# A window attention stage with another order of steps, and its mask moved from TensorE to VectorE

## The chip, the cores and the metric

One NeuronCore of a Trainium2 chip runs the whole program. The metric is the device time of one execution in microseconds (us); less is better. TensorE is called PE in the rows, VectorE DVE, ScalarE ACT, GpSimd POOL and SyncE (which starts the DMAs) SP.

## The reference, cut to what matters

Four layers follow one another on x of shape (4, 96, 96, 128): window attention (L0), a grouped 3x3 convolution with batch norm (L1), and two stacks of 1x1, 3x3 and 1x1 convolutions (L2, L3). The change touches the attention alone:

```python
qkv = x.reshape(Bs * H * W, C) @ W_qkv + b_qkv          # C = 128, 8 heads of 16
q, k, v = ...                                            # windows of 64 tokens
q, k = _rope2(q), _rope2(k)
attn = jnp.einsum('bhnd,bhmd->bhnm', q * SCALE, k)
attn = attn + mask                                       # 0 or -inf
attn = jax.nn.softmax(attn, axis=-1)
out = jnp.einsum('bhnm,bhmd->bhnd', attn, v)
out = jnp.roll(out, shift=(4, 4), axis=(1, 2))
out = out @ W_proj + b_proj
```

The mask is 0 where two tokens of a window lie in the same region of the image and -inf elsewhere. With the image's side of 96 only the windows of the last block row hold more than one region.

## The kernel before, in words

x (all four images, 128 channels on 128 partitions) stays in SBUF. `attention_stage` works on it in 4 images of 6 block rows of 6 steps, 144 steps in all. A step is 4 windows of 64 tokens (QUAD = 256 columns), for all 8 heads. A `BlockRow` is `masked` when it is the last of its image (r = 5), so 24 steps are masked.

Every engine runs its own program over the same steps (`all_steps`), with the order written out by hand, and waits on counting semaphores. Three steps are in flight: in step n, TensorE makes the scores of step n, turns the probabilities of step n-1 and projects the inputs of step n+2. In step n (j is the step's place in its block row) the orders are:

- TensorE (`step`, L672): `score(n)` (L618: 16 matmuls into ps_s, and in masked rows 16 more that add -FAR through two tables, L633); `weigh(n-2)` (L647: 32 matmuls of probabilities with v, L654); for j >= 2 `project(row, j-2)` (L665: one 128x384 product of the previous block row's output); `turn_probs(n-1)` (L636: 8 transposes, L641, each four behind POOL's scaling of its half p); `project_in(n+2)` (L590: k, then q, L599); `project_v(n+1)` (L604, L612).
- VectorE (`step`, L538): for both halves p of the scores a reduce_max (L546) and a subtraction (L549); `turn_k(n+2)` (L526, L532); for j >= 2 `add_projection(row, j-2)` (L561, L567 and L570); for both p a sum (L557) and a reciprocal (L559).
- ScalarE (`step`, L487): the exponential of p=0 (L490); `keep_o(n-2)` (L465); `turn_back(n-1)` for both p (L504, copies of 128x512 to at_prob_t, L507); the exponential of p=1; `keep_q(n+2)`; `keep_v(n+1)` (L446, L453); `normalise_x(n+3)`.
- GpSimd (`step`, L420): `rotate_k(n+2)`; the scaling of both halves of the probabilities (L425); `rotate_q(n+2)` (L406 twice, L412).
- SyncE (`spread`): four DMAs that spread k(n+2) over a block-diagonal buffer.

`weigh` waits for the copies that `turn_back` makes, `keep_o` for `weigh`, `project` for the `keep_o` that completes a block row and for the addition of the tile before.

Of the kernel before, what the change touches and what calls it, by code (L numbers as in the profile page):

```python
# [18 lines left out]
ALU = mybir.AluOpType  # L19
# [9 lines left out]
HEADS, HD, WIN = 8, 16, 64  # L29
QUAD = 4 * WIN  # L30
ROW_STEPS = SIDE // 16
STEPS = ROW_STEPS * ROW_STEPS
ROLL = 4
FAR = 3.0e38
# [8 lines left out]
C_ID, C_GAVG = 0, 128  # L43
C_SAME, C_OWN, C_END = 256, 384, 608

T_CQ, T_SQ, T_CK, T_SK, T_IS, T_FAR, T_END = 0, 64, 128, 192, 256, 320, 384


def constants(images):
# [17 lines left out]
def attention_tables():  # L67


    out = np.zeros((P, T_END), np.float32)  # L70
    inv = (1.0 / 10000.0 ** (np.arange(4, dtype=np.float32) / 4)).astype(np.float32)
    c = np.arange(P)
    d = interleaved() % HD
    n = np.arange(WIN)
    pos = np.where((d < 8)[:, None], (n // 8)[None], (n % 8)[None]).astype(np.float32)
    ang = (pos * inv[d % 4][:, None]).astype(np.float32)
    sign = np.where(d % 8 < 4, -1.0, 1.0)[:, None]
    cos, sin = np.cos(ang), np.sin(ang) * sign
    out[:, T_CQ:T_CQ + WIN], out[:, T_SQ:T_SQ + WIN] = cos * HD ** -0.5, sin * HD ** -0.5
    out[:, T_CK:T_CK + WIN], out[:, T_SK:T_SK + WIN] = cos, sin  # L80

    region = np.array([0, 0, 0, 0, 1, 1, 2, 2])[n // 8]
    of = (c % WIN)[:, None]
    out[:, T_IS:T_IS + WIN] = region[None] == of
    out[:, T_FAR:T_FAR + WIN] = np.where((region[None] != of) & (of < 3), -FAR, 0.0)
    return out


# [216 lines left out]
def attention_stage(sh, weights, x_dram):  # L305
    nc, B = sh.nc, sh.images
    with ExitStack() as ctx:
# [21 lines left out]
        s = {n: sh.sem(f"at_{n}") for n in (  # L329
            "bv_done", "b_out", "zeroed", "xn", "v", "k",  # L330
            "qk", "k_turned", "q_kept", "q_turned",
            "q_r", "k_r", "v_bd", "scores", "top", "shifted", "exped", "summed", "inv",
            "normed", "turned", "copied", "pv", "o_buf", "projected", "added",
            "counted", "x_stored")}
        kbd_in = [sh.sem(f"at_kbd_in{i}") for i in range(2)]
# [97 lines left out]
        @block.scalar  # L433
        def _(act):
            act.wait_ge(s["zeroed"], 3)
            act.sem_inc(s["copied"], 2)
            act.sem_inc(s["o_buf"], 1)

            def normalise_x(q, i, image, col):
                wait(act, s["qk"], q - 1)  # L440
                wait(act, s["v"], q - 1)
                nc.scalar.activation(xn[i][:, :], sh.x[:, bass.ds(col, QUAD)], ACT.Identity,  # L442
                                     scale=sh.gscale[:, bass.ds(image, 1)],
                                     bias=sh.gshift[:, bass.ds(image, 1)]).then_inc(s["xn"], 1)

            def keep_v(q, k):  # L446
                act.wait_ge(s["v"], q + 1)
                if not is_prologue(q):
                    act.wait_ge(s["pv"], q - 1)
                for half in range(2):  # L450
                    rows = slice(WIN * half, WIN * (half + 1))
                    out = v_bd[k][rows, :, :, HD * half:HD * (half + 1)]
                    last = nc.scalar.activation(  # L453
                        out, ps_v[rows, :].rearrange("p (w h d) -> p w h d", w=4, d=HD), ACT.Copy)
                last.then_inc(s["v_bd"], 1)

            def keep_q(q):
                act.wait_ge(s["qk"], q + 1)
                wait(act, s["q_r"], q)
                for m in range(2):  # L460
                    last = nc.scalar.activation(turn[m][:, :], ps_q[:, m * QUAD:(m + 1) * QUAD],  # L461
                                                ACT.Identity, bias=bias[:, m:m + 1])
                last.then_inc(s["q_kept"], 1)

            def keep_o(n, half, j):  # L465

                act.wait_ge(s["pv"], n + 2)
                o = o_buf[half][:, :].rearrange("p (r e c f) -> p r e c f", e=2, c=SIDE // 2, f=2)
                col = (16 * j + ROLL) // 2
                inside = min(8, SIDE // 2 - col)  # L470
                for e in range(2):
                    src = ps_o[:, 2 * WIN * e:2 * WIN * (e + 1)].rearrange("p (f i j) -> p i j f", f=2, j=8)
                    last = nc.scalar.activation(o[:, :, e, col:col + inside, :], src[:, :, 0:inside, :],
                                                ACT.Copy)
                    if inside < 8:
                        last = nc.scalar.activation(o[:, :, e, 0:8 - inside, :], src[:, :, inside:8, :],
                                                    ACT.Copy)
                last.then_inc(s["o_buf"], 1)

            def prologue():  # L480
                for q in range(2):
                    normalise_x(q, q, 0, q * QUAD)
                    keep_q(q)
                keep_v(0, 0)
                normalise_x(2, 0, 0, 2 * QUAD)

            def step(n, j, row):  # L487
                for p in range(2):
                    act.wait_ge(s["shifted"], n * 2 + p + 3)
                    nc.scalar.activation(prob[j % 2][p][:, :, :], prob[j % 2][p][:, :, :],  # L490
                                         ACT.Exp).then_inc(s["exped"], 1)
                    if p == 0:
                        if j == 2 and not row.first:
                            act.wait_ge(s["projected"], row.number * 4 - 3)
                        if n >= 2:
                            keep_o(n - 2, row.half if j >= 2 else 1 - row.half, (j - 2) % ROW_STEPS)
                        if n >= 1:
                            turn_back(n - 1, 0)
                            turn_back(n - 1, 1)
                keep_q(n + 2)  # L500
                keep_v(n + 1, (j + 1) % 3)
                normalise_x(n + 3, (j + 1) % 2, *row.ahead(j, B))

            def turn_back(n, p):  # L504
                act.wait_ge(s["turned"], n * 2 + p + 5)
                act.wait_ge(s["pv"], n + 1)
                nc.scalar.activation(prob_t[p][:, :, :], ps_t[p][:, :].rearrange("p (h n) -> p h n", h=4),  # L507
                                     ACT.Copy).then_inc(s["copied"], 1)

            def tail(row):  # L510
                n = B * STEPS - 1
                keep_o(n - 1, 1, ROW_STEPS - 2)
                for p in range(2):
                    turn_back(n, p)
                keep_o(n, 1, ROW_STEPS - 1)

            all_steps(act, prologue, step, tail)

        @block.vector
        def _(dve):  # L520
# [17 lines left out]
            def step(n, j, row):  # L538
                i = j % 2
                dve.wait_ge(s["scores"], n + 1)  # L540
                for p in range(2):
                    src = ps_s[:, :, QUAD * p:QUAD * (p + 1)].rearrange("p b (h m) -> p b h m", m=WIN)
                    out = prob[i][p][:, :, :].rearrange("p (b h) m -> p b h m", b=2)
                    split = [P, 2, HEADS // 2, WIN]
                    dve.wait_ge(s["turned"], n * 2 + p + 1)
                    nc.vector.reduce_max(top[p][:, :].rearrange("p (b h) -> p b h", b=2), src, AX.X)\  # L546
                        .then_inc(s["top"], 1)
                    dve.wait_ge(s["top"], 2 * n + p + 1)
# [34 lines left out]
        def _(pe):  # L583
# [31 lines left out]
                            start=True, stop=True)  # L615
                last.then_inc(s["v"], 1)

            def score(n, i, masked):  # L618
                pe.wait_ge(s["q_r"], n + 1)
                pe.wait_ge(kbd_in[i], (n - i) * 32 + 64)  # L620
                pe.wait_ge(s["shifted"], n * 2 + 2)
                for wdw in range(4):
                    p = wdw // 2
                    rows = slice(WIN * (wdw % 2), WIN * (wdw % 2 + 1))
                    for half in range(2):
                        heads = slice(P // 2 * half, P // 2 * (half + 1))
                        out = ps_s[rows, half, QUAD * p:QUAD * (p + 1)].rearrange("p (h m) -> p h m", m=WIN)
                        last = nc.tensor.matmul(out, q_r[i][heads, WIN * wdw:WIN * (wdw + 1)],
                                                k_bd[i][heads, :, WIN * wdw:WIN * (wdw + 1)], start=True,
                                                stop=not masked)  # L630
                        if masked:
                            far = tables[heads, T_FAR:T_FAR + WIN].unsqueeze(1).broadcast_to([WIN, HEADS // 2, WIN])
                            last = nc.tensor.matmul(out, tables[heads, T_IS:T_IS + WIN], far, start=False, stop=True)  # L633
                last.then_inc(s["scores"], 1)

            def turn_probs(n, i):  # L636
# [33 lines left out]
                                 start=True, stop=True).then_inc(s["projected"], 1)  # L670

            def step(n, j, row):  # L672
                score(n, j % 2, row.masked)
                if n >= 2:
                    weigh(n - 2, (j + 1) % 3)
                if j >= 2 and not row.first:
                    project(row, j - 2)
                if n >= 1:
                    turn_probs(n - 1, (j + 1) % 2)
                project_in(n + 2, j % 2)  # L680
                project_v(n + 1, (j + 1) % 2)

            def tail(row):
                n = B * STEPS - 1
                weigh(n - 1, 1)
                turn_probs(n, 1)
                weigh(n, 2)
                for i in range(4):
# [1096 lines left out]
```

## Time and profile before

| | |
|---|---|
| median of 3 runs | 2286.87 us (2285.83 to 2287.92) |
| the profiled execution's own time | 2286.87 us |
| its span, from the first to the last instruction | 2285.1 us |
| TensorE busy | 2013.6 us (88%) |
| VectorE busy | 1645.6 us (72%) |
| ScalarE busy | 1179.8 us (52%) |
| GpSimd busy | 1049.7 us (46%) |
| attention stage, first reduce_max to the last addition | from 98.8 to 1032.8 us |

A row of the timeline has the start of an instruction or of a run of equal ones (in us from the span's start), its duration, the engine, the line of the kernel, the operation and its tiles, and in brackets how long the engine was idle before it and what ended that. A row of the windows has the stretch, its length, then the busy us (and the number of instructions) of PE, PE's weight loads (PEld), DVE, ACT and POOL, then TensorE's granted clock as a share of its full speed, the DMA engines' busy share and GB/s. A busy share says how much of the time an engine worked, not whether the end of the program waited for it.

### The profile page before, as it was taken

How to read it: one execution, taken by the hardware profiler on the slowest of the kernel's cores; microseconds unless marked ns; L12 is line 12 of the kernel's file. 1: busy time of each engine (PE TensorE's matmuls, PEld its weight loads, DVE VectorE, ACT ScalarE, POOL GpSimd, SP SyncE). 2: the span in 40 equal slices, each digit the busy share in tenths (PEclk: the TensorE clock that was granted, in tenths of full speed). 3: DMA queues.
4: the chain of work that ended last, by engine and by line, in shares of the span. 5: the costliest groups of instructions: out<-in, count | busy, mean ns of one | idle time of the engine just before them, and what ended most of it. 6: DMA issues, size and time to landing. Idle time of an engine off the chain costs nothing. (4 is left out here: it accounts for less than half of the span.)

```text
span 2285.1 us, 72910 instructions
## 1 busy us (share of the span) xinstructions
PE 2013.6 (88%) x29714; PEld 1108.6 (49%) x29714; DVE 1645.6 (72%) x3434; ACT 1179.8 (52%) x2577; POOL 1049.7 (46%) x1228
## 2 busy tenths in 40 slices
PE   5699999999999998987997389889999989999996
PEld 4466565556555655564564133333444433333332
DVE  5588888888889888873424788887667665555652
ACT  5477777777777777761222455444344433333330
POOL 0387777777777777767800453332222211111100
PEclk9799999999999999997998699999999999999997
DMA  8201111111111111112445767784444444444434
GB/s 268 89 25 51 36 50 36 51 37 51 36 51 37 50 36 50 36 48 70 102 108 147 291 232 223 233 232 121 142 133 135 130 122 126 117 123 124 123 90 107
DMA packets 225595, 243.79 MB, mean 107 GB/s; under 512 B 125680, under 2 KB 192496, under 8 KB 225264
## 3 DMA queue, kind: packets, MB, share of 16 engines
q1 hardware_dynamic: 225264, 239.13, 35.3%
q8 instruction: 238, 3.90, 0.7%
q14 instruction: 93, 0.76, 0.1%
HBM read 92.48 MB, written 89.65 MB: 80 GB/s over the span
## 5 line engine op out<-in xcount | busy, mean ns | idle before, releaser
L1237 POOL TENSOR_SCALAR l_x<-l_x,l_scale,l_shift 128x384 f32<-128x384 f32 x192 | 150.0, 781 | 595.5 <-PE banks L1655 590.7
L425 POOL TENSOR_TENSOR at_prob<-at_prob,at_inv 128x512 f32<-128x512 f32 x288 | 294.1, 1042 | 117.1 <-DVE at_inv L559 111.8
L1613 PE MATMUL banks<-l_a,l_taps 128*32 128x384 f32 x3456 | 311.6, 491 | 19.5 <-ACT l_r L1309 19.5
L1628 PE MATMUL banks<-l_above,l_taps 128*32 128x384 f32 x1728 | 308.2, 490 | 6.6 <-ACT l_above L1324 4.4
L1628 PE MATMUL banks<-l_below,l_taps 128*32 128x384 f32 x1728 | 307.0, 490 | 0.0
L1320 ACT ACTIVATE l_above<-l_below 96x384 f32<-96x384 f32 x144 | 75.5, 524 | 441.9 <-DVE l_below L1499 231.3
L490 ACT ACTIVATE at_prob<-at_prob 128x512 f32<-128x512 f32 x288 | 185.7, 645 | 227.9 <-DVE at_prob L549 227.9
L599 PE MATMUL banks<-at_xn,at_w 128*64 128x256 f32 x2336 | 287.8, 389 | 3.8 <-ACT at_xn L442 3.8
L1485 DVE COPY l_old<-l_a 32x384 f32<-32x384 f32 x576 | 244.0, 424 | 11.4
L641 PE MATMUL banks<-const,at_prob 128*128 128x128 f32 x1152 | 180.4, 284 | 54.7 <-POOL at_prob L425 51.6
L1613 PEld LDWEIGHTS banks<-l_a,l_taps 128*32 128x32 f32 x3456 | 119.2, 110 | 189.4 <-issue 189.4
L406 POOL TENSOR_TENSOR at_turn<-at_turn,at_tables 128x256 f32<-128x256 f32 x292 | 207.1, 731 | 1.9 <-ACT at_turn L461 1.9
L549 DVE TENSOR_TENSOR at_prob<-banks,at_top 128x512 f32<-128x512 f32 x288 | 199.2, 692 | 9.9
L1499 DVE SCALAR_TENSOR_TENSOR l_below<-banks,p_b,l_old 128x384 f32<-128x384 f32 x144 | 88.9, 617 | 160.2 <-PE banks L1628 156.2
L599 PEld LDWEIGHTS banks<-at_xn,at_w 128*64 128x64 f32 x2336 | 156.2, 138 | 93.5 <-issue 27.9
L546 DVE TENSOR_REDUCE at_top<-banks 128x8 f32<-128x512 f32 x288 | 191.9, 666 | 8.8 <-PE banks L633 6.3
L1628 PEld LDWEIGHTS banks<-l_above,l_taps 128*32 128x32 f32 x1728 | 109.8, 110 | 172.4 <-issue 164.2
L641 PEld LDWEIGHTS banks<-const,at_prob 128*128 128x128 f32 x1152 | 124.4, 141 | 133.9 <-POOL at_prob L425 118.4
L920 PE MATMUL banks<-x_res,c_w 32*32 32x475 f32 (+3 forms) x5760 | 182.5, 556 | 6.8 <-issue 6.3
L557 DVE TENSOR_REDUCE at_total<-at_prob 128x8 f32<-128x512 f32 x288 | 188.0, 653 | 0.0
L532 DVE SCALAR_TENSOR_TENSOR at_turn<-banks,at_bias,at_tables 128x256 f32<-128x256 f32 x292 | 127.8, 480 | 81.4 <-PE banks L599 81.4
L1655 PE MATMUL banks<-l_x,l_m_b 128*32 128x384 f32 x1536 | 168.7, 508 | 10.3 <-ACT l_a L1296 9.8
(161 smaller groups left out, 3545.5 us busy)
## 6 DMA issues: line engine op xcount, KB each, us to landing
l_x<-both SPq DMA_DIRECT2D x48, 768.0 KB, 4.5
l_rows<-l_r SPq DMA_DIRECT2D x768, 48.0 KB, 2.0
l_work<-both SPq DMA_DIRECT2D x36, 768.0 KB, 5.8
at_k_bd<-at_k SPq DMA_DIRECT2D x584, 32.0 KB, 1.8
load_raw<-in_x SPq DMA_DIRECT2D x36, 512.0 KB, 4.4
both<-l_x SPq DMA_DIRECT2D x24, 768.0 KB, 3.8
out<-l_x SPq DMA_DIRECT2D x24, 768.0 KB, 4.5
both<-x_res SPq DMA_DIRECT2D x20, 768.0 KB, 3.5
```

The lines of the kernel that those rows point to most:

```text
L406: last = nc.gpsimd.tensor_tensor(grid, grid, tables[:, at:at + WIN].unsqueeze(1).broadcast_to([P, 4, WIN]), ALU.mult)
L425: nc.gpsimd.tensor_tensor(prob[i][p][:, :, :], prob[i][p][:, :, :], inv[i][p][:, :].unsqueeze(2).broadcast_to([P, HEADS, WIN]), ALU.mult). ...
L490: nc.scalar.activation(prob[j % 2][p][:, :, :], prob[j % 2][p][:, :, :], ACT.Exp).then_inc(s["exped"], 1)
L546: nc.vector.reduce_max(top[p][:, :].rearrange("p (b h) -> p b h", b=2), src, AX.X)\
L549: nc.vector.tensor_tensor(out, src, top[p][:, :].rearrange("p (b h) -> p b h", b=2).unsqueeze(3).broadcast_to(split), ALU.subtract).then_i ...
L557: nc.vector.reduce_sum(total[p][:, :], prob[i][p][:, :, :], AX.X).then_inc(s["summed"], 1)
L599: last = nc.tensor.matmul(out[part, :], w[:, m * P + P // 2 * half:m * P + P // 2 * (half + 1)], xn[i][:, :], start=True, stop=True)
L641: last = nc.tensor.transpose(ps_t[p][:, hp * P:(hp + 1) * P], prob[i][p][:, 2 * hp:2 * hp + 2, :].rearrange("p h m -> p (h m)"), sh.const[ ...
L920: last = nc.tensor.matmul(out[:, r0:r1, c0:c1], w[quarter(r), dy + 1, dx + 1, :], image[quarter(r), top + r0 + dy:top + r1 + dy, c0 + dx:c ...
L1485: last = nc.vector.tensor_copy(grid(old[q][block_rows(i), k % OLD_RING[q], :]), a[block_rows(q), k % A_RING, 1 + i:1 + i + 3 * TR + 1:TR, ...
L1613: last = nc.tensor.matmul(grid(acc(k)[block_rows(c), :]), e[kind_of(k)][:, dy + 1, dx, :], a[:, k % A_RING, rows_, dx:dx + SIDE], start=(d ...
L1628: last = nc.tensor.matmul(grid(acc(k)[block_rows(c), :]), d[kind_of(k)][:, i, dx, block_rows(c)], of[i][:, groups(k), dx:dx + SIDE], start ...
```

## The change

It has two parts. First, the order of the steps: `weigh` works on step n-1 instead of n-2 and comes after `project_in`; `project` comes after `weigh`, at j = 1 to 4 instead of 2 to 5; `project_v` comes right after `score`. On ScalarE `keep_v` moves ahead of the two `turn_back`, right behind the first exponential, and `keep_o`, now of step n-1, to the place between `keep_q` and `normalise_x`. VectorE's order and `add_projection`'s steps (2 to 5) stay. Second, the mask: the 16 matmuls of a masked step go, and VectorE takes the minimum of the scores (in PSUM) and a table of FAR and -FAR (in SBUF) instead, once for each p, and writes it to at_prob in SBUF; reduce_max and the subtraction then read at_prob.

```diff
@@ -490,15 +488,15 @@  (ScalarE, step)
                     if p == 0:
-                        if j == 2 and not row.first:
-                            act.wait_ge(s["projected"], row.number * 4 - 3)
-                        if n >= 2:
-                            keep_o(n - 2, row.half if j >= 2 else 1 - row.half, (j - 2) % ROW_STEPS)
-                        if n >= 1:
+                        keep_v(n + 1, (j + 1) % 3)
+                        if not row.starts(j):
                             turn_back(n - 1, 0)
                             turn_back(n - 1, 1)
                 keep_q(n + 2)
-                keep_v(n + 1, (j + 1) % 3)
+                if j == 1 and not row.first:
+                    act.wait_ge(s["projected"], row.number * 4 - 3)
+                if not row.starts(j):
+                    keep_o(n - 1, row.half if j else 1 - row.half, (j - 1) % ROW_STEPS)
                 normalise_x(n + 3, (j + 1) % 2, *row.ahead(j, B))
...
@@ -543,6 +540,11 @@  (VectorE, step)
                     dve.wait_ge(s["turned"], n * 2 + p + 1)
+                    if row.masked:
+                        table = tables[:, T_LIM:T_LIM + WIN].unsqueeze(1).unsqueeze(1).broadcast_to(split)
+                        nc.vector.tensor_tensor(out, src, table, ALU.min).then_inc(s["limited"], 1)
+                        src = out
+                        dve.wait_ge(s["limited"], row.b * (2 * ROW_STEPS) + 2 * j + p + 1)
...
@@ -624,13 +626,10 @@  (TensorE, score)
-                        last = nc.tensor.matmul(out, q_r[i][heads, WIN * wdw:WIN * (wdw + 1)],
-                                                k_bd[i][heads, :, WIN * wdw:WIN * (wdw + 1)], start=True,
-                                                stop=not masked)
-                        if masked:
-                            far = tables[heads, T_FAR:T_FAR + WIN].unsqueeze(1).broadcast_to([WIN, HEADS // 2, WIN])
-                            last = nc.tensor.matmul(out, tables[heads, T_IS:T_IS + WIN], far, start=False, stop=True)
+                        last = nc.tensor.matmul(
+                            ps_s[rows, half, QUAD * p:QUAD * (p + 1)].rearrange("p (h m) -> p h m", m=WIN),
+                            q_r[i][heads, WIN * wdw:WIN * (wdw + 1)],
+                            k_bd[i][heads, :, WIN * wdw:WIN * (wdw + 1)], start=True, stop=True)
...
@@ -670,19 +669,18 @@  (TensorE, step)
-                score(n, j % 2, row.masked)
-                if n >= 2:
-                    weigh(n - 2, (j + 1) % 3)
-                if j >= 2 and not row.first:
-                    project(row, j - 2)
-                if n >= 1:
+                score(n, j % 2)
+                project_v(n + 1, (j + 1) % 2)
+                if not row.starts(j):
                     turn_probs(n - 1, (j + 1) % 2)
                 project_in(n + 2, j % 2)
-                project_v(n + 1, (j + 1) % 2)
+                if not row.starts(j):
+                    weigh(n - 1, (j + 2) % 3)
+                if 1 <= j <= 4 and not row.first:
+                    project(row, j - 1)
```

The rest of it: the two tables of the mask (T_IS, T_FAR) become one (T_LIM, FAR where the regions are equal, -FAR elsewhere), and the tails lose their first `weigh(n - 1)` and `keep_o(n - 1)`, which the last step has done.

## Rows read from the trace of the kernel before

**Rows 1.** Windows, a masked and an unmasked row: busy us by engine, granted clock, DMA.

```profile
285.19:324.54 39.35, 38.27 (x639) 27.15 (x628) 34.30 (x69) 27.82 (x68) 29.27 (x37) 1.00 0.13 42
324.54:362.88 38.34, 34.85 (x536) 22.71 (x536) 34.16 (x70) 27.92 (x68) 29.27 (x37) 1.00 0.13 43
```

**Rows 2.** Timeline, VectorE: first reduce_max of three block rows (the first one masked).

```profile
285.19 0.65 DVE L546 TENSOR_REDUCE at_top<-banks 128x8 f32<-128x512 f32 x1
...
324.54 0.65 DVE L546 TENSOR_REDUCE at_top<-banks 128x8 f32<-128x512 f32 x1
...
362.88 0.65 DVE L546 TENSOR_REDUCE at_top<-banks 128x8 f32<-128x512 f32 x1
```

**Rows 3.** Timeline, all engines, a step without projection (unmasked).

```profile
405.91 0.20 DVE L559 RECIPROCAL at_inv<-at_total 128x8 f32<-128x8 f32 x1
...
406.19 2.04 POOL L425 TENSOR_TENSOR at_prob<-at_prob,at_inv 128x512 f32<-128x512 f32 x2
...
406.82 0.65 DVE L546 TENSOR_REDUCE at_top<-banks 128x8 f32<-128x512 f32 x1
...
408.19 1.42 POOL L406 TENSOR_TENSOR at_turn<-at_turn,at_tables 128x256 f32<-128x256 f32 x2
408.23 0.64 ACT L490 ACTIVATE at_prob<-at_prob 128x512 f32<-128x512 f32 x1 [0.85 <-DVE at_prob L549]
...
408.29 0.66 PE L641 MATMUL banks<-const,at_prob 128*128 128x128 f32 x4 [0.19 <-POOL at_prob L425]
...
410.01 0.88 DVE L532 SCALAR_TENSOR_TENSOR at_turn<-banks,at_bias,at_tables 128x256 f32<-128x256 f32 x2 [0.49 <-PE banks L599]
```

**Rows 4.** Timeline, the step after it, the first with a projection.

```profile
411.22 1.09 PE L628 MATMUL banks<-at_k_bd,at_q 64*64 64x256 f32 x16
411.51 0.20 DVE L559 RECIPROCAL at_inv<-at_total 128x8 f32<-128x8 f32 x1
411.60 0.76 ACT L453 ACTIVATE at_v_bd<-banks 64x256 f32<-64x256 f32 x2
...
412.46 0.65 PE L654 MATMUL banks<-at_prob_t,at_v_bd 128*32 128x64 f32 x32
...
413.04 0.91 PE L669 MATMUL banks<-at_o,at_w 128*128 128x384 f32 x2
...
413.79 1.04 PE L641 MATMUL banks<-const,at_prob 128*128 128x128 f32 x8
...
415.89 0.88 DVE L532 SCALAR_TENSOR_TENSOR at_turn<-banks,at_bias,at_tables 128x256 f32<-128x256 f32 x2 [0.77 <-PE banks L599]
...
418.50 0.20 DVE L559 RECIPROCAL at_inv<-at_total 128x8 f32<-128x8 f32 x1
```

**Rows 5.** Timeline, the first step of a masked row: the last scores and what follows.

```profile
290.94 0.68 PE L633 MATMUL banks<-at_tables 64*64 64x256 f32 x8
...
291.69 0.69 DVE L546 TENSOR_REDUCE at_top<-banks 128x8 f32<-128x512 f32 x1 [0.81 <-PE banks L633]
...
294.35 0.87 DVE L532 SCALAR_TENSOR_TENSOR at_turn<-banks,at_bias,at_tables 128x256 f32<-128x256 f32 x2
```

**Rows 6.** Timeline, the stage's tail: a copy on ScalarE and the weigh behind it.

```profile
1020.23 0.60 ACT L507 ACTIVATE at_prob_t<-banks 128x512 f32<-128x512 f32 x1 [0.86 <-PE banks L641]
...
1020.88 1.08 PE L654 MATMUL banks<-at_prob_t,at_v_bd 128*32 128x64 f32 x32 [0.69 <-ACT at_prob_t L507]
```

**Rows 7.** Timeline, a later stage: the same additions on GpSimd and on VectorE.

```profile
1261.67 1.80 POOL L1222 TENSOR_TENSOR l_x<-l_x,l_work 128x768 f32<-128x768 f32 x1 [0.91 <-ACT l_work L1269]
1261.74 2.55 DVE L1379 TENSOR_TENSOR l_x<-l_x,l_work 128x768 f32<-128x768 f32 x1
...
1272.84 0.94 DVE L1379 TENSOR_TENSOR l_x<-l_x,l_work 128x768 f32<-128x768 f32 x1
```

**Rows 8.** Groups of instructions, VectorE, attention stage: count, busy us, mean ns, idle before.

```profile
L549 DVE TENSOR_TENSOR at_prob<-banks,at_top 128x512 f32<-128x512 f32 x288 | 199.2, 692 | 9.9
```

**Rows 9.** Windows, a stretch of a later stage with TensorE less busy (columns of rows 1).

```profile
1308.00:1329.00 21.00, 14.20 (x168) 5.15 (x168) 19.99 (x31) 10.27 (x15) 17.46 (x18) 1.00 0.94 318
```

More of the change, by code:

```diff
@@ L44 @@
 C_SAME, C_OWN, C_END = 256, 384, 608
-T_CQ, T_SQ, T_CK, T_SK, T_IS, T_FAR, T_END = 0, 64, 128, 192, 256, 320, 384
+T_CQ, T_SQ, T_CK, T_SK, T_LIM, T_END = 0, 64, 128, 192, 256, 320
 def constants(images):
@@ L82, in attention_tables @@
     region = np.array([0, 0, 0, 0, 1, 1, 2, 2])[n // 8]
-    of = (c % WIN)[:, None]
-    out[:, T_IS:T_IS + WIN] = region[None] == of
-    out[:, T_FAR:T_FAR + WIN] = np.where((region[None] != of) & (of < 3), -FAR, 0.0)
+    out[:, T_LIM:T_LIM + WIN] = np.where(region[c % WIN][:, None] == region[None], FAR, -FAR)
     return out
@@ L331, in attention_stage @@
             "qk", "k_turned", "q_kept", "q_turned",
-            "q_r", "k_r", "v_bd", "scores", "top", "shifted", "exped", "summed", "inv",
+            "q_r", "k_r", "v_bd", "scores", "limited", "top", "shifted", "exped", "summed", "inv",
             "normed", "turned", "copied", "pv", "o_buf", "projected", "added",
@@ L511, in tail @@
                 n = B * STEPS - 1
-                keep_o(n - 1, 1, ROW_STEPS - 2)
                 for p in range(2):
@@ L616, in project_v, with score @@
                 last.then_inc(s["v"], 1)
-            def score(n, i, masked):
+            def score(n, i):
                 pe.wait_ge(s["q_r"], n + 1)
@@ L626, in score @@
                         heads = slice(P // 2 * half, P // 2 * (half + 1))
-                        out = ps_s[rows, half, QUAD * p:QUAD * (p + 1)].rearrange("p (h m) -> p h m", m=WIN)
-                        last = nc.tensor.matmul(out, q_r[i][heads, WIN * wdw:WIN * (wdw + 1)],
-                                                k_bd[i][heads, :, WIN * wdw:WIN * (wdw + 1)], start=True,
-                                                stop=not masked)
-                        if masked:
-                            far = tables[heads, T_FAR:T_FAR + WIN].unsqueeze(1).broadcast_to([WIN, HEADS // 2, WIN])
-                            last = nc.tensor.matmul(out, tables[heads, T_IS:T_IS + WIN], far, start=False, stop=True)
+                        last = nc.tensor.matmul(
+                            ps_s[rows, half, QUAD * p:QUAD * (p + 1)].rearrange("p (h m) -> p h m", m=WIN),
+                            q_r[i][heads, WIN * wdw:WIN * (wdw + 1)],
+                            k_bd[i][heads, :, WIN * wdw:WIN * (wdw + 1)], start=True, stop=True)
                 last.then_inc(s["scores"], 1)
@@ L672, in step @@
             def step(n, j, row):
-                score(n, j % 2, row.masked)
-                if n >= 2:
-                    weigh(n - 2, (j + 1) % 3)
-                if j >= 2 and not row.first:
-                    project(row, j - 2)
-                if n >= 1:
+                score(n, j % 2)
+                project_v(n + 1, (j + 1) % 2)
+                if not row.starts(j):
                     turn_probs(n - 1, (j + 1) % 2)
                 project_in(n + 2, j % 2)
-                project_v(n + 1, (j + 1) % 2)
+                if not row.starts(j):
+                    weigh(n - 1, (j + 2) % 3)
+                if 1 <= j <= 4 and not row.first:
+                    project(row, j - 1)
             def tail(row):
                 n = B * STEPS - 1
-                weigh(n - 1, 1)
                 turn_probs(n, 1)
```

## The prediction

> **What bounds the kernel now.** The change touches the attention stage alone, so I read that stage: the windows of one masked and one unmasked block row, the starts of VectorE's first reduce_max (L546), the timeline of a step with and without projection, the stage's tail, and one place elsewhere, where VectorE and GpSimd read SBUF at once. I call the 24 block rows rows, their six steps j=0..5. Four rows (r=5) are masked. In every time below, x is the start of a step's first L546, R the end of its sums, i.e. the start of its first L559 (reciprocal), T the start of its L532 (turn_k), S the start of its score matmuls, W that of its weigh matmuls.
>
> No engine is full: an unmasked row has TensorE busy 34.85 us and VectorE 34.16 us of 38.34, a masked one TensorE 38.27 and VectorE 34.30 of 39.35 [rows 1, 2]. A ring of four engines bounds it. R at 405.91 lets POOL scale the probabilities (406.19, two of 1.04), the second one lets TensorE transpose (408.29, which had waited for it), behind that stands project_in, its k half lets VectorE turn k (T 410.01), and VectorE's sums follow: next R 411.51 [rows 3, 4]. So R to T is 4.10 and T to R 1.50, period 5.60. Where a projection is added (j=2..5) T to R is 2.61 (415.89 to 418.50) [rows 4], period 6.71. From R to the next x is 0.91 (405.91 to 406.82), and x to T takes 2.66 when nothing is waited for (291.69 to 294.35) [rows 3, 4, 5]: VectorE's own work is 5.07 or 6.18 a step, so it idles some 0.53 in a step. Of the row's 38.34, 2x5.60+4x6.71 = 38.04 is the ring; 0.28 is lost at j=2, where TensorE comes late: project stands ahead of the transposes, and T is 415.89 instead of 411.51+4.10 = 415.61 [rows 4]. The masked row is 1.01 longer: 16 mask matmuls delay the scores at j=0 (L633 last at 290.94, ends 291.62, L546 at 291.69) [rows 2, 5].
>
> **Part 1: new order on TensorE and ScalarE, one step less lag.** The ring is not touched: POOL, transposes, project_in, turn_k, sums keep their places, so 5.60 and 6.71 are floors in unmasked rows. What can be won there is the 0.28 at j=2. The DMAs, SP's and POOL's queues keep their order.
>
> But weigh(n-1) now waits for the copies of probabilities transposed in the same step, ScalarE does these behind exp and keep_v, and behind weigh on TensorE stands the next score. That is a second ring: x to exp 1.41 (406.82 to 408.23); exp 0.66 (0.64 long [rows 3]); keep_v (two, 0.76 long [rows 4], overlapping the next one by perhaps 0.1: 0.68, between 0.65 and 0.76); two copies 1.10 (0.60 [rows 6] and 0.50 behind it); ScalarE to TensorE 0.05 (copy ends 1020.83, weigh 1020.88 [rows 6]); so W = x+3.90. Weigh to the next matmuls 0.60 (412.46 to 413.04 is 0.58 [rows 4]), score 1.09 and 0.07 to L546 [rows 4, 5]. Sum 5.66, 5.63 to 5.74: 0.06 above the 5.60. keep_v moved ahead of the copies, and the shorter lag, make that ring; it is hidden in steps with an addition (6.71). keep_o now waits on ScalarE for weigh of its own step, and behind it stands normalise_x(n+3): weigh ends at x+4.55, ScalarE comes there at about x+5.0 (after the second exp and keep_q), and project_in needs the result over a step later, so I cost it at nothing; were weigh 0.5 later, it would show as ScalarE idle first.
>
> At j=1 project follows weigh, 0.75 (413.04 to 413.79 [rows 4]), while VectorE has no addition to hide it. Count from R of the step before j=0: x0 = 0.91, W0 = 4.81, S1 = 5.41, x1 = 6.57; W1 = 6.57+3.94 (the first max and subtract take 0.04 longer when the scores came last) = 10.51, S2 = W1+0.60+0.75 = 11.86. From S to T it is 4.67 now (411.22 to 415.89); project leaves that stretch (0.75), project_v takes weigh's place at about its price, and weigh's wait for keep_v goes (keep_v ends 412.36, weigh starts 412.46, the score was done at 412.31: 0.15) [rows 4]. 3.77, so T2 = 15.63. The ring alone would give 5.60+5.60+4.10 = 15.30. So 0.33 is lost at j=2, where 0.28 is lost now: the row costs 0.05 more. At j=2..4 project also waits for the addition of the tile before, which VectorE does right behind turn_k, at about the time that weigh ends; the second ring is 5.66+0.75 = 6.41 there, below 6.71. x19 rows = +1; row 0 (steps of 5.66) +0.3. Part 1: **+1**. Bounds: -5 (19x0.28, no loss left) and +10 (keep_v at 0.76 counts twice up to T2, 0.16; so would 0.1 more for the two semaphores between the engines, 0.2; and 0.1 for score to project_v: +0.5 a row).
>
> **Part 2: the mask.** It removes 16 matmuls in each of 24 steps. TensorE had room for most of them, so they are worth the 1.01 of a masked row: -4.0, which the row totals below contain. It adds two minima of 128x512 (one PSUM, one SBUF input) on VectorE to each step. The trace has no minimum; the nearest row is the subtraction of the same shape and the same kinds of input, 0.692 [rows 8], 0.72 with the wait for the semaphore behind it. The cheapest operation of that size in this stage is the reduce, 0.65 [rows 3]. Then reduce_max reads SBUF (0.65, as the sum does) and the subtraction has both inputs in SBUF. x to T becomes 0.72+0.68+0.61+0.72+0.68+0.61 = 4.02, VectorE now bounds: R+0.91+4.02 is above R+4.10. Steps: 4.02+1.50+0.91 = 6.43 and 7.54. Row: 2x6.43+4x7.54 = 43.0; at j=2 the score is late as in part 1: from x1, W = +3.90+0.72, +1.35, +1.16 is 7.13 against 6.43, +0.7. 43.7 against 39.35: +4.35, x4 = **+17.4**.
>
> **Part 3: the subtraction with two SBUF inputs.** Now it reads one of them from PSUM. The nearest rows, VectorE's tensor_tensor on two SBUF tensors of 128x768 beside the same on POOL: 0.94 us alone at 1272.84, but 2.55 at 1261.74 when POOL had begun 0.07 before (1261.67, 1.80 long): it ended 0.82 after POOL's end, i.e. it stood until 0.12 ahead of it [rows 7]. In a masked step the first such subtraction would start at x+1.40 (0.72+0.68). POOL starts rotate_q (L406, 0.73 each) at 408.19 = x+1.37 [rows 3]. So POOL is there 0.03 earlier, and VectorE stands until 1.37+0.73-0.12 = 1.98: 0.58 lost. The second subtraction falls at x+3.99, when POOL's last rotate_q is done at 3.96, so it costs nothing. Bounds: 0 a step (the subtraction gets in first) and 1.2 (both wait). I take 0.58, because the start times say so: 24 x 0.57 = **+14**.
> The Trainium skill ("SBUF — State Buffer", Who interferes with whom) says the same of a VectorE instruction with two SBUF inputs beside a GpSimd one that reads SBUF: the second to issue is blocked for the whole of the first. By it the race of 0.03 us decides between the sum below and rival 2; the rows above agree, with 1.6 us of standing.
>
> **Sum.** +1+17.4+14 = +32.4. The profiled execution took 2286.87 (span 2285.1, 1.8 around it), which is the median too: **2319**.
>
> **Rivals.**
> 1. *The forecast*: VectorE bounds the masked rows and stands behind POOL once a step: 2319. 0.42.
> 2. *No collision*: the subtraction goes first and POOL waits, which is busy 29.27 us of 39.35 [rows 1] and can. 2286.9+18.4 = 2305. The 0.03 us that decide are as small as a pipeline offset. 0.28.
> 3. *The weigh ring is longer* in the 20 unmasked rows (keep_v, changes of weights): +0.5 a row, with the collision 2329, without it 2315. Against it: ScalarE's neighbours mostly overlap. 0.13.
> 4. *Both subtractions collide* in most masked steps: 24x0.6 more, 2333. 0.07.
> 5. *TensorE's clock falls in masked rows*, where TensorE's work is that of an unmasked row, 34.85 in 47, 74% busy. The granted clock was 1.00 over 21 us with TensorE busy 14.20 (68%) [rows 9]. At the lower level (1.2 instead of 2.4 GHz) the k half's stretch of the ring would be some 1 us longer in each of 24 steps: 2343. 0.04.
> 6. *Faster*: the minimum costs little, part 1 gives back its whole 5.3. The idle VectorE time in a masked row is 39.35-2x5.07-4x6.18 = 4.5; twelve minima fit into it and 1.3 us a row more of gain at 0.48 us each. At 0.35 it would be 2286.9-5.3-1.2 = 2280. VectorE's subtraction and reduce of this size are above 0.6, so 0.04. That the mask's matmuls are not left out, or nothing changes: 0.02.
>
> The range goes from rival 2 with part 1 at its best (2299) to 3 with the collision and some of 4 (2333). Faster by over 0.2% (4.6 us, about what a measurement of this kernel tells from no change) 0.04, within 0.02, slower 0.94.
>
> **What the profile would show.** Unmasked rows 38.2 to 38.6 us between L546 starts, with j=2 still late by 0.3; if they are 38.04, part 1 was too dear; if 38.8 or more, rival 3. Before weigh TensorE waits for the copy at_prob_t. Masked rows near 47 (43.7 in rival 2); the minimum at 0.69; the subtraction's mean in masked rows near 0.98 with a longest of 1.27, its p=0 the long one, in rival 2 all 0.69 and L406 longer instead. The granted clock stays 1.00. I am wrong if a step's T no longer follows 4.10 after R in unmasked j=3..5.

## The result, and the profile after

The changed kernel takes 2324.83 us (median of 5 runs, 2323.87 to 2326.91) against 2286.87 before: ratio 1.0163, 95% interval 1.0148 to 1.0176, so it is slower by 38 us. The forecast was 2319 us, with a range of 2299 to 2333.

Its profiled execution took 2317.36 us (span 2315.6). The attention stage, from the first reduce_max to the end of the last addition, is 969.4 us long against 934.0 (98.78 to 1032.81 before, 95.76 to 1065.15 after): +35.4. A second profile of the same kernel (below) gave 969.2. The stages ahead of it and behind it differ by some us from one execution to the next without any change in them (over the eight profiles of this document 94.5 to 99.2 us ahead of it and 1250.4 to 1255.4 behind it), so the stage is the length to explain.

The same starts as in [rows 2], VectorE's timeline of the changed kernel (in masked rows the first instruction is now the minimum, L545):

```profile
282.98 0.65 DVE L545 TENSOR_TENSOR at_prob<-banks,at_tables 128x512 f32<-128x512 f32 x1
...
330.24 0.65 DVE L548 TENSOR_REDUCE at_top<-banks 128x8 f32<-128x512 f32 x1
...
368.73 0.65 DVE L548 TENSOR_REDUCE at_top<-banks 128x8 f32<-128x512 f32 x1
```

A masked row takes 47.26 us (39.35 before), an unmasked one 38.49 (38.34). The windows that answer to [rows 1], with the same columns:

```profile
282.98:330.24 47.26, 35.95 (x536) 21.98 (x536) 45.25 (x81) 26.68 (x68) 31.83 (x37) 1.00 0.10 35
330.24:368.73 38.49, 35.67 (x536) 21.97 (x536) 34.58 (x70) 26.68 (x68) 29.27 (x37) 1.00 0.13 43
```

In the masked row VectorE is busy 45.25 of 47.26 us: it is the bound, where it had 5 us to spare. GpSimd is busy 2.6 us longer than in an unmasked row, with the same instructions; most of it is rotate_q, as shown next.

**The masked row.** The timeline of its first step, VectorE and GpSimd:

```profile
284.36 1.87 POOL L404 TENSOR_TENSOR at_turn<-at_turn,at_tables 128x256 f32<-128x256 f32 x2
284.39 1.25 DVE L551 TENSOR_TENSOR at_prob<-at_prob,at_top 128x512 f32<-128x512 f32 x1
...
285.56 0.68 DVE L545 TENSOR_TENSOR at_prob<-banks,at_tables 128x512 f32<-128x512 f32 x1
```

Rotate_q starts 0.03 us ahead of the subtraction. The subtraction then takes 1.25 instead of 0.69, and GpSimd's pair 1.87 instead of 1.42: its second half stands in turn behind the subtraction. The first subtraction is long in all 24 masked steps: GpSimd is there 0.03 to 0.20 us earlier, and the subtraction takes 1.25 to 1.07, the less the longer GpSimd has been at work (0.03 ahead 1.25, 0.09 ahead 1.19, 0.20 ahead 1.07). The groups of this row on VectorE and GpSimd (columns of [rows 8]):

```profile
L551 DVE TENSOR_TENSOR at_prob<-at_prob,at_top 128x512 f32<-128x512 f32 x12 | 11.4, 954 | 0.4
L548 DVE TENSOR_REDUCE at_top<-at_prob 128x8 f32<-128x512 f32 x12 | 8.2, 686 | 0.4
L545 DVE TENSOR_TENSOR at_prob<-banks,at_tables 128x512 f32<-128x512 f32 x12 | 8.1, 678 | 0.6 <-PE banks L629 0.6
```

```profile
L404 POOL TENSOR_TENSOR at_turn<-at_turn,at_tables 128x256 f32<-128x256 f32 x12 | 10.8, 917 | 0.0
L410 POOL TENSOR_TENSOR at_q<-at_turn 128x256 f32<-128x256 f32 x6 | 4.7, 787 | 0.5
```

The minimum costs 0.68 us, the subtraction 0.95 on average, its p=0 being long and its p=1 0.69. That p=1 reads the same kinds of input at its normal length is a first sign that neither two SBUF inputs nor an input just written make it long by themselves.

**The unmasked row.** Timeline of its steps j=0 to 2, the instructions that make the second ring (from reduce_max over the exponential, the copies and weigh back to the next score and reduce_max):

```profile
406.30 0.20 DVE L561 RECIPROCAL at_inv<-at_total 128x8 f32<-128x8 f32 x1
...
407.21 0.65 DVE L548 TENSOR_REDUCE at_top<-banks 128x8 f32<-128x512 f32 x1
...
408.62 0.63 ACT L488 ACTIVATE at_prob<-at_prob 128x512 f32<-128x512 f32 x1 [2.21 <-DVE at_prob L551]
...
409.15 0.75 ACT L451 ACTIVATE at_v_bd<-banks 64x256 f32<-64x256 f32 x2
...
409.93 1.08 ACT L505 ACTIVATE at_prob_t<-banks 128x512 f32<-128x512 f32 x2
...
411.14 0.65 PE L653 MATMUL banks<-at_prob_t,at_v_bd 128*32 128x64 f32 x32
...
411.72 1.09 PE L629 MATMUL banks<-at_k_bd,at_q 64*64 64x256 f32 x16
...
412.88 0.69 DVE L548 TENSOR_REDUCE at_top<-banks 128x8 f32<-128x512 f32 x1
...
417.37 0.91 PE L668 MATMUL banks<-at_o,at_w 128*128 128x384 f32 x2
...
418.21 1.09 PE L629 MATMUL banks<-at_k_bd,at_q 64*64 64x256 f32 x16
...
419.38 0.69 DVE L548 TENSOR_REDUCE at_top<-banks 128x8 f32<-128x512 f32 x1 [0.88 <-PE banks L629]
...
422.03 0.86 DVE L529 SCALAR_TENSOR_TENSOR at_turn<-banks,at_bias,at_tables 128x256 f32<-128x256 f32 x2
...
424.63 0.20 DVE L561 RECIPROCAL at_inv<-at_total 128x8 f32<-128x8 f32 x1
...
428.73 0.88 DVE L529 SCALAR_TENSOR_TENSOR at_turn<-banks,at_bias,at_tables 128x256 f32<-128x256 f32 x2
```

From one L548 to the next it takes 5.67 at j=0 and 6.50 at j=1, where project (L668) stands in the way. At j=2 VectorE waits 0.88 us for the scores, and its turn_k (L529) comes at 422.03, 15.73 after the sums of the step before the row (406.30), where the first ring alone would give 15.30. Behind that the first ring holds again: from a step's sums to the next turn_k, 424.63 to 428.73, it takes 4.10.

### The profile page after: what moved, and what is told of

The parts are those of the page before. It is cut to its first block and busy times, and to the rows that moved or that the text cites. A ratio compares the mean times of both kernels' runs of the same rounds, so it can differ in the third digit from the quotient of the medians.

```text
span 2315.6 us, 72190 instructions
## 1 busy us (share of the span) xinstructions
PE 2016.2 (87%) x29330; PEld 1068.7 (46%) x29330; DVE 1700.2 (73%) x3482; ACT 1150.2 (50%) x2577; POOL 1060.1 (46%) x1228
## 5 line engine op out<-in xcount | busy, mean ns | idle before, releaser
L1611 PE MATMUL banks<-l_a,l_taps 128*32 128x384 f32 x3456 | 313.1, 493 | 19.6 <-ACT l_r L1307 19.6
L404 POOL TENSOR_TENSOR at_turn<-at_turn,at_tables 128x256 f32<-128x256 f32 x292 | 215.4, 759 | 1.7 <-ACT at_turn L459 1.7
L548 DVE TENSOR_REDUCE at_top<-banks 128x8 f32<-128x512 f32 x240 | 163.7, 682 | 24.6 <-PE banks L629 24.1
L551 DVE TENSOR_TENSOR at_prob<-banks,at_top 128x512 f32<-128x512 f32 x240 | 165.9, 691 | 8.2
L1664 PE MATMUL banks<-l_rows,p_m 128*32 128x384 f32 x1536 | 168.6, 508 | 3.8 <-DVE l_x L1464 3.8
```

What stands on the lines that cost most here:

```text
L404: last = nc.gpsimd.tensor_tensor(grid, grid, tables[:, at:at + WIN].unsqueeze(1).broadcast_to([P, 4, WIN]), ALU.mult)
L1611: last = nc.tensor.matmul(grid(acc(k)[block_rows(c), :]), e[kind_of(k)][:, dy + 1, dx, :], a[:, k % A_RING, rows_, dx:dx + SIDE], start=(d ...
L1664: last = nc.tensor.matmul(grid(ps_f[block_rows(c), :]), m3[:, kind_of(k), block_rows(c)], rows[:, k % ROWS_RING, i:i + TR, :], start=True, ...
```

## The experiments

**The minimum written to PSUM.** The subtraction then has one SBUF input; nothing else differs.

```diff
-                        nc.vector.tensor_tensor(out, src, table, ALU.min).then_inc(s["limited"], 1)
-                        src = out
+                        nc.vector.tensor_tensor(src, src, table, ALU.min).then_inc(s["limited"], 1)
```

> The changed kernel, but the minimum is written back over the scores in PSUM, and reduce_max and the subtraction read PSUM. The subtraction then has one SBUF input, as in unmasked rows. If it stood behind GpSimd (forecast): it falls from a mean of 0.88 us (longest 1.25) to 0.69, rotate_q's multiplications from a mean of 0.76 to 0.73, masked rows from 47.3 to 43.7 us, total 2287+3+17 = 2307. If its length came from reading its input where the minimum had just been written, or from something else in masked rows: PSUM only moves it, rows stay at 46 to 47.3, total 2317 or more.

Measured: 2312.16 us (ratio to before 1.0097, 1.0076 to 1.0118), stage 957.3 instead of 969.4, three whole masked rows 44.24, 44.24 and 45.03. The start of its first masked row, and the groups of that row:

```profile
287.35 1.42 POOL L404 TENSOR_TENSOR at_turn<-at_turn,at_tables 128x256 f32<-128x256 f32 x2
287.40 0.69 DVE L550 TENSOR_TENSOR at_prob<-banks,at_top 128x512 f32<-128x512 f32 x1
```

```profile
L550 DVE TENSOR_TENSOR at_prob<-banks,at_top 128x512 f32<-128x512 f32 x12 | 8.3, 691 | 0.4
L545 DVE TENSOR_TENSOR banks<-banks,at_tables 128x512 f32<-128x512 f32 x12 | 8.3, 689 | 0.6 <-PE banks L628 0.6
```

```profile
L404 POOL TENSOR_TENSOR at_turn<-at_turn,at_tables 128x256 f32<-128x256 f32 x12 | 8.5, 731 | 0.0
```

The subtraction is back at 0.69 and rotate_q at 0.73, though both still run at the same time. (The "mean of 0.88" of the expectation is the median of the changed kernel's subtractions, and its 0.76 counts the unmasked rows too; the means to compare are those of the masked row, 0.95 to 0.69 and 0.92 to 0.73.) So the long subtraction was neither its own work nor the wait for the minimum: it stood behind GpSimd, and only because it read both inputs from SBUF. That was worth 3.0 us a masked row (47.26 to 44.24) and 12 in the stage. The rival is out. The total missed the expected 2307 by 5 us: a masked row without the collision is 44.24 and not 43.7 (2 us), the unmasked rows cost 3 us, as expected, and the rest is one step at a lower clock (0.8) and the other stages.

**The mask alone.** The kernel before with the changed kernel's minimum, table and score.

```diff
+                    if row.masked:
+                        nc.vector.tensor_tensor(out, src, table, ALU.min).then_inc(s["limited"], 1)
+                        src = out
...
-                            last = nc.tensor.matmul(out, tables[heads, T_IS:T_IS + WIN], far, start=False, stop=True)
```

> The kernel before with the minimum on VectorE in place of the mask matmuls, all orders as before. Forecast's mechanism: the collision does not depend on the order of steps. Masked steps 7.0 us without and 8.1 with an addition, masked row 46.5 to 47, unmasked rows 38.34 as before, total 2287+30 = 2317. Rival (the collision or the length of masked rows comes from the new order): masked rows 43 to 44, total 2304.

Measured: 2314.42 us (ratio 1.0118, 1.0094 to 1.0141), stage 964.8 (+30.7), masked rows 46.57 each, steps 7.02 and 8.13, unmasked rows 38.33 but for three of 38.58 to 39.68 (the longest is taken up at the end; why the other two are 0.3 us longer is open). The subtraction and rotate_q of its first masked row:

```profile
L552 DVE TENSOR_TENSOR at_prob<-at_prob,at_top 128x512 f32<-128x512 f32 x12 | 11.6, 969 | 0.4
```

```profile
L404 POOL TENSOR_TENSOR at_turn<-at_turn,at_tables 128x256 f32<-128x256 f32 x12 | 11.2, 955 | 0.0
```

The collision is in the mask's move, not in the order of steps, as forecast: with the old order the subtraction is as long as with the new one.

**The order alone.** The changed kernel's orders with the mask matmuls on TensorE.

```diff
-                score(n, j % 2)
+                score(n, j % 2, row.masked)
```

> The changed kernel's orders with the mask matmuls on TensorE as before. Second ring (x, exp, keep_v, copies, weigh, score, next x): unmasked rows 38.48 as in the changed kernel, and in masked rows the 16 extra matmuls (0.9 us) now stand in that ring: 5.7+0.9 = 6.6 at j=0, 7.4 at j=1 to 4, 6.7 at j=5, row 43, total 2287+3+14 = 2304. Rival (the order costs only what unmasked rows show, TensorE has room for the mask): masked rows 39.5, total 2290.

Measured: 2302.89 us (ratio 1.0061, 1.0040 to 1.0081), stage 949.5 (+15.5), unmasked rows 38.48, masked rows 42.49: steps of 6.61, four of 7.43, 6.17. Its first masked row:

```profile
286.38:328.86 42.48, 39.80 (x632) 26.52 (x627) 34.42 (x69) 26.72 (x68) 29.27 (x37) 1.00 0.12 39
```

TensorE is busy 39.80 of 42.48 us and VectorE no more than before. The rival (no more than the unmasked rows show) is out: since the second ring passes through score, the 16 matmuls of each masked step, which cost 1.01 us a row in the old order, cost 4.0 in the new one (42.49 against 38.48). The two parts are therefore not additive: +15.5 and +30.7 alone, +35.4 together. In a masked row the order alone costs 3.1 us, the mask alone 7.2, both together 7.9, because the move of the mask takes away the matmuls that the new order had made dear.

**The changed kernel once more**, for the spread of its times; no edit.

> The changed kernel unchanged, for a second profile and more times: the profiled execution took 2317.4 us, the others 2323.9 to 2326.9, and one masked row of the profile was 0.7 us longer than the other three (its step j=2 took 8.93 instead of 8.12). If the difference is the race between the subtraction and rotate_q, a slower profile shows steps of 8.9 us in more masked rows, with unmasked rows still 38.48; 7.5 us would be 9 to 10 such steps. If it lies elsewhere, the attention stage has the same length in both.

Measured: 2322.97 us median (2320.71 to 2329.83), ratio 1.0159; the profiled execution 2320.71. Unmasked rows 38.47, masked rows 47.25, 47.93, 47.24: the same as in the first profile, the longer one again the second. So the second reading holds: this profiled execution was 3.4 us slower than the first one with a stage of the same length (969.2 against 969.4), and the difference lies ahead of the stage, which begins at 99.07 instead of 95.76. The race between subtraction and rotate_q comes out the same way in all 24 steps of both. There is no profile of an execution at the median itself, and what makes the other stages vary by some us is open.

**The addition ahead of turn_k, in the kernel before.** If the first ring is what bounds it, taking work out of the ring should make the step shorter, until something else bounds it.

```diff
-                turn_k(n + 2)
                 if j >= 2 and not row.first:
                     add_projection(row, j - 2)
+                turn_k(n + 2)
```

> The kernel before, with the addition of the projection moved ahead of turn_k on VectorE (two lines swapped), mask and all other orders as before. If the first ring (sums, scaling, transposes, project_in, turn_k, sums) bounds, the addition's 1.11 us leaves its stretch behind turn_k and fills the 0.5 us in which VectorE waits for k: steps with addition become bound by VectorE's own work, 6.2 instead of 6.71, the late projection at j=2 is covered, unmasked rows 2x5.6+4x6.2 = 36.0 instead of 38.34, masked rows 39.2 (TensorE's 6.7 a step), total 2287-45 = 2242. Rival: something else holds 6.71 (POOL's queue or the scores): rows stay at 38.3, total 2287.

Measured: **2232.80 us**, ratio 0.9772 (0.9753 to 0.9792), stage 876.6 instead of 934.0. Unmasked rows 35.72 (36.09 just ahead of a masked one), masked rows 37.98. VectorE's timeline of a step with an addition:

```profile
400.20 0.65 DVE L546 TENSOR_REDUCE at_top<-banks 128x8 f32<-128x512 f32 x1
...
402.81 0.61 DVE L567 SCALAR_TENSOR_TENSOR x_res<-banks,at_b_out,x_res 128x384 f32<-128x384 f32 x1
...
403.94 0.86 DVE L532 SCALAR_TENSOR_TENSOR at_turn<-banks,at_bias,at_tables 128x256 f32<-128x256 f32 x2
...
405.42 0.20 DVE L559 RECIPROCAL at_inv<-at_total 128x8 f32<-128x8 f32 x1
...
406.33 0.65 DVE L546 TENSOR_REDUCE at_top<-banks 128x8 f32<-128x512 f32 x1
```

turn_k follows the addition with no wait, T to R is 1.48 in this step too, and the step is 6.13 long: VectorE's own work, where 6.18 was worked out for it. So of the addition's 1.11 us, taken out of the ring, the step gained 0.58 (6.71 to 6.13). This is the first ring shown by experiment, and a version faster than both kernels. The size was underrated: 45 us were expected and 54 came, as most unmasked rows are 0.3 us shorter than expected and the masked ones 1.2; the steps of these took 5.90 to 6.59, where TensorE had been expected to hold them at 6.7.

**The same swap in the changed kernel.**

> The changed kernel with the same swap of two lines. If its second ring (x, exp, keep_v, copies, weigh, project, score, next x) is real and 6.49 long at j=1 to 4, the swap can't help there as it does in the kernel before: unmasked rows 5.7+4x6.5+6.2 = 37.8 instead of 38.48, masked rows near 47 as now (VectorE bounds), total 2324-12 = 2312. Rival (only the first ring counts): rows 36.0, total 2278.

Measured: 2307.24 us (ratio 1.0093, 1.0075 to 1.0112), stage 956.0 (13.4 less than 969.4); unmasked rows 37.81 (one 38.11): steps of 5.68, four of 6.49, 6.16; masked rows 47.26. reduce_max at the start of the steps j=2 and 3 of its row from 328.25 on, waiting for the score:

```profile
340.42 0.69 DVE L548 TENSOR_REDUCE at_top<-banks 128x8 f32<-128x512 f32 x1 [0.89 <-PE banks L629]
...
346.91 0.69 DVE L548 TENSOR_REDUCE at_top<-banks 128x8 f32<-128x512 f32 x1 [0.24 <-PE banks L629]
```

With the first ring shortened the second one alone gives the step, and it is 6.49 with a project in it, as expected from the changed kernel's trace. The total, 2307, is 5 us below the expected 2312; the stage gained 13.4 where 12 had been expected. The same two lines are worth 57 us in the old order and 13 in the new one.

## Why the prediction was right

The mechanisms were those forecast, but that the sum came so near is in part luck: parts 1 and 2 and the clock were priced too low by 2.0, 2.2 and 0.7 us, and the collision too high by 2. By its own steps, the stage's +35.4 against the 32.4 summed:

1. *The first ring holds in the new order.* Right: R to T is 4.10 in steps j=3 to 5 of an unmasked row, and the swap showed what it is worth. So the moved keep_o and normalise_x cost nothing there, as said.
2. *The second ring, 5.66 long, 6.41 with project.* Right in its place, a little short: 5.67 and 6.50. Its parts: x to weigh 3.93 (3.90 said), weigh to score 0.58 (0.60), score to x 1.16. Within x to weigh two errors nearly cancel: keep_v took 0.78 up to the next copy, just above the upper end of 0.76, and the exponential ahead of it only 0.53 instead of 0.66. The 6.50 is longer than said mainly because project took 0.84 up to the score (417.37 to 418.21) and not 0.75. From S to T it was 3.82, not 3.77. At j=2 0.43 is lost instead of 0.33, so an unmasked row costs 0.15 more than before, not 0.05: +3.0 in the 20 rows where part 1 said +1. This is the term that was mis-sized most, relative to its size. That part 1 is small on balance hid what the experiment with the order alone showed: in masked rows the new order costs 3.1 us each, as long as the mask is on TensorE.
3. *The minimum at 0.69 and VectorE as the bound.* Right: 0.68, and 0.69 when written to PSUM. Without the collision a masked row is 44.24, said 43.7; the steps are 6.50 and 7.64 instead of 6.43 and 7.54, as the max behind the minimum took 0.69 and not 0.65. That makes 4.9 us a row over the kernel before and +19.6 for part 2, said +17.4.
4. *The collision, 0.58 a step for p=0, nothing for p=1.* Right in kind: the first subtraction is up to 1.25 long, 0.56 over its 0.69, the second 0.69. By the steps it is worth 0.5 (7.02 against 6.50, 8.13 against 7.64), 3.0 a row instead of 3.4: +12, said +14. Part of the difference is that GpSimd starts 0.07 or more ahead in most steps, and not 0.03, so that less of its work is left to wait for. Rival 2, that the subtraction gets in first, did not come about in any of the 24 masked steps of the four profiles with that subtraction's two SBUF inputs. With the minimum in PSUM the subtraction has one SBUF input and runs beside GpSimd at its normal 0.69. The Trainium skill ("SBUF — State Buffer", Who interferes with whom) says that a VectorE instruction with at most one SBUF input does not contend with GpSimd; that run agrees.
5. *The granted clock stays 1.00.* Missed in one step. In the second masked row step j=2 took 8.93 instead of 8.12. TensorE had waited 1.67 us for the copies and 0.36 more ahead of project. The matmuls of the changed kernel there:

```profile
542.52 0.65 PE L653 MATMUL banks<-at_prob_t,at_v_bd 128*32 128x64 f32 x32 [1.67 <-ACT at_prob_t L505]
543.54 0.88 PE L668 MATMUL banks<-at_o,at_w 128*128 128x384 f32 x2 [0.36 <-DVE x_res L569]
544.35 1.94 PE L629 MATMUL banks<-at_k_bd,at_q 64*64 64x256 f32 x16
```

the windows around it, the lower clock by itself (the next to last row), and the same place of the first masked row (the last):

```profile
540.00:543.00 3.00, 1.33 (x40) 0.77 (x36) 2.93 (x7) 2.90 (x7) 0.68 (x2) 1.00 0.01 3
543.00:546.00 3.00, 2.63 (x31) 1.10 (x20) 2.50 (x6) 1.53 (x5) 1.78 (x3) 0.74 0.07 22
546.00:549.00 3.00, 3.00 (x32) 2.40 (x30) 2.60 (x4) 0.12 (x1) 2.92 (x4) 0.69 0.10 30
549.00:552.00 3.00, 2.17 (x46) 1.21 (x42) 2.93 (x6) 2.96 (x7) 0.68 (x2) 1.00 0.00 0
544.50:547.50 3.00, 3.00 (x33) 1.81 (x30) 2.16 (x6) 0.03 (x1) 2.61 (x3) 0.50 0.15 47
300.33:303.33 3.00, 1.33 (x40) 0.77 (x36) 2.93 (x7) 2.89 (x7) 0.68 (x2) 1.00 0.00 0
```

At the granted 0.50 (1.2 GHz, the lower of the two levels) the score took 1.94 us instead of 1.09, and the step 0.8 longer: rival 5's mechanism in 1 of 24 steps, worth 0.7 us, where it had been priced for all of them. Why this step is open: in the first masked row TensorE waited the same 1.67 and 0.36 us at this place and was as little busy (1.33 of 3 us), and its score took 1.09 at a granted clock of 1.00.

The account of the stage: the three whole masked rows cost 7.91, 8.60 and 7.91 more than before, the last one with the tail 7.9, together 32.3 (said 31.4); the unmasked rows 3.0 (said 1). The medians differ by 38 us; the 2.6 that the stage does not explain lie within the interval of that difference (34 to 40 us).

## What to carry to other kernels

Where no engine is full, find the ring of engines that sets the period (each waits for the one before it, and the first for the last) and write down each of its hand-overs. What is put into the ring costs its full length (the 16 mask matmuls 0.93 a step in the new order), and what is taken out of it is gained until something else bounds the step (1.11 taken out, 0.58 gained). Here two swapped lines brought 54 us, while the new order and the mask moved off a busy TensorE cost 38. An operation moved from one engine to another should be priced by the receiver's idle time per step (0.5 us here against 1.4 us added) and by where its inputs lie: with the result in PSUM instead of SBUF the same minimum cost 12 us less. When a pipeline's lag is shortened, the hand-overs that it had hidden can form a ring of their own, and other work on it becomes dearer: the mask's matmuls went from 1.0 to 4.0 us a row.

## What the runs showed that was not expected

- The clock can fall for one step in a stage at full clock. Besides the step above, which fell in both profiles of the changed kernel, in the kernel with the minimum in PSUM one step took 8.43 instead of 7.64, with a granted clock of 0.63 over four us (780 to 784), and in the kernel with the mask alone a step just behind a masked row took 6.95 instead of 5.60, with 0.59 over three (568 to 571). Ahead of them TensorE had been busy 2.44 of 4 us and 3.76 of 6, and ahead of the step above 1.33 of 3. In the kernel before, the stage ran at 1.00 from 98.78 to 1018 and at 0.50 only in its tail (1020 to 1032).
- Two edits of the same stage were far from additive (+15.5 and +30.7 alone, +35.4 together).
- A GpSimd instruction waits for VectorE too: rotate_q's two multiplications took 1.87 us together instead of 1.42, as the second one stood behind the subtraction. GpSimd had time to spare in these rows, so that this wait is not seen in the length of the steps.
